# Row broadcasts issued by SyncE instead of ScalarE, and one pair of modulation products moved from the first attention into its projection

## What was changed

The broadcasts of the rows of pairs 1, 2 and 3 are issued by SyncE, in the order of its loads: that of pair 1 ahead of pair 3's weights, that of pair 2 after two attention weights of layer 1, that of pair 3 after layer 1's feed-forward bias. Pair 3's sixteen products leave unit 25 of the first attention; eight of them go into each of the two places of the projection where three fill-in products stood. Pair 3's rows get a buffer of their own (a part of `otok`).

```diff
 BETWEEN0 = [(3, "pm", 1, 0), (4, "pm", 1, 1), (6, "mx", 2), (9, "ms", 2),
-            (14, "mx", 3), (22, "mx", 4), (23, "pk", 0), (25, "ms", 3),]
-ROWS_OUT0 = {8: 1, 10: 2, 26: 3}
-ROWS_TO_ALL0 = {11: 1, 13: 2, 29: 3}
+            (14, "mx", 3), (22, "mx", 4), (23, "pk", 0)]
+ROWS_OUT0 = {8: 1, 10: 2}
...
-    add("pk0.1", "T", 2)
+    add("pk0.1", "T", 2), add("ms3", "T")
...
-        modraw = [raw[:, 0, :], raw[:, 1, :], spare, spare, spare, spare]
+        modraw = [raw[:, 0, :], raw[:, 1, :], spare, otok[:, 1, 0:HALF], spare, spare]
...
             sp.dma_start(maskk_f[:, :], t["maskk"]).then_inc(ld["consts"], 16)
+            rows_to_all(sp, 1)
             load_pair(3)
             sp.dma_start(wk1[:, :, :], chunks(t["wk1"])).then_inc(ld["kvq1"], 16)
             sp.dma_start(wq1[:, :, :], chunks(t["wq1"])).then_inc(ld["kvq1"], 16)
+            rows_to_all(sp, 2)
             sp.dma_start(wv1[:, :, :], chunks(t["wv1"])).then_inc(ld["kvq1"], 16)
...
             row_to_all(bias[:, :], t["b1"], ld["bias1"])
+            rows_to_all(sp, 3)
             load_pair(4)
...
-                if n > 2:
-                    act.wait_ge(ld[f"put{n - 1}"], 16)
+                if n > 3:
+                    act.wait_ge(ld["put2" if n == 4 else "put4"], 16)
...
                 if u in ROWS_OUT0:
                     rows_out(act, ROWS_OUT0[u])
-                if u in ROWS_TO_ALL0:
-                    rows_to_all(act, ROWS_TO_ALL0[u])
                 if u == 20:
                     raw_values("pv0.0", 0)
+            act.wait_ge(ld["put1"], 16)
             raw_values("pv0.1", 1)
             for i in range(2):
                 filled(act, f"tr0.{i}")
                 copy(oT0[0:H0 * HD0, i * HALF:(i + 1) * HALF], f"tr0.{i}", bank(f"tr0.{i}")[0:H0 * HD0, 0:HALF])
+            mod_rows(3)
+            rows_out(act, 3)
             carried(0)
...
                 mm.then_inc(fill(job), 1)
-                keep_clock("h1.1", 3)
+                mod_sum(3, (2 * i, 2 * i + 1))
                 for q in (2 * i, 2 * i + 1):
```

## The program it belongs to

```python
mod = (silu(c) @ wmod).reshape(B, 6, 1, -1)        # six rows of 512 for each layer
sa, ca, ga, sb, cb, gb = (mod[:, i] for i in range(6))
ga, gb = bounded(ga), bounded(gb)                  # sign(g) * max(|g|, 0.25)
h = layernorm(x) * (1 + ca) + sa
x = x + ga * attention(h)                          # layer 0: 8 heads of 8, no mask
h = layernorm(x) * (1 + cb) + sb                   # layer 1: 32 heads of 16, causal
x = x + gb * ffn(h)                                # base product + low-rank experts
```

## The kernel as it stood

| what | value |
|---|---|
| median of 3 runs | 225.59 us |
| the profiled execution's own time | 225.89 us |
| its span, slowest core (core 1) | 223.8 us |
| spans of the eight cores | 219.5 to 223.8 us |
| busy: PE / DVE / ACT / POOL | 89% / 53% / 42% / 36% |

### Its profile

How to read it: one execution, slowest core, us unless ns; L and a number is a source line. 1 busy time by engine, 2 the same in 40 slices (tenths; PEclk the granted TensorE clock), 3 DMA queues, 4 the chain that set the end, 5 groups by cost and what they waited for, 6 DMA issues and landing times. The chain is left out here.

```text
span 223.8 us, 3841 instructions; the slowest of 8 cores (219.5 to 223.8 us)
## 1 busy us (share of the span) xinstructions
PE 199.2 (89%) x1430; PEld 133.6 (60%) x1430; DVE 118.7 (53%) x343; ACT 93.2 (42%) x177; POOL 79.9 (36%) x110
## 2 busy tenths in 40 slices
PE   3879999964999999998899699989898899899994
PEld 3745674422434568977697587565565556547782
DVE  2612897661339089589841476556776421137442
ACT  4914775514376221200212443468646368611110
POOL 7700003200089966404310000607999900113400
PEclk9999999996599999999999859999999999999999
DMA  7997795899930550190159000037000020000002
GB/s 167 268 293 274 249 324 182 242 254 236 213 114 3 129 203 0 29 346 0 50 104 346 23 0 3 0 62 267 4 0 3 1 95 3 0 3 0 0 0 94
DMA packets 13907, 25.64 MB, mean 115 GB/s; under 512 B 2029, under 2 KB 5121, under 8 KB 13890
## 3 DMA queue, kind: packets, MB, share of 16 engines
q1 hardware_dynamic: 13146, 23.82, 35.2%
q10 hardware_dynamic: 744, 1.59, 3.1%
HBM read 24.34 MB, written 0.54 MB: 111 GB/s over the span
## 5 line engine op out<-in xcount | busy, mean ns | idle before, releaser
L794 ACT ACTIVATE PR<-K 128x512 f32<-128x512 f32 (+2 forms) x48 | 24.2, 527 | 14.6 <-PE K L1549 14.1
L929 DVE TENSOR_REDUCE mpad<-X 128x1 f32<-128x512 f32 x32 | 20.8, 686 | 14.8 <-PE X L1223 14.8
L1526 PE MATMUL X<-KS,QS 96*128 96x512 f32 (+1 forms) x64 | 21.9, 405 | 5.0 <-DVE mpad L1067 4.2
L699 ACT ACTIVATE PR<-K 128x512 f32<-128x512 f32 x32 | 18.6, 598 | 15.2 <-PE K L1241 7.6
L1067 DVE CUSTOM_DVE_ANT_0 war<-X,maskq 128x384 f32<-128x384 f32 (+3 forms) x32 | 15.0, 489 | 12.7 <-PE X L1526 12.6
L1547 PE MATMUL K<-QS,KS 128*128 128x512 f32 (+2 forms) x48 | 18.8, 414 | 0.0
L1067 DVE CUSTOM_DVE_ANT_0 wqk<-X,maskq 128x512 f32<-128x512 f32 (+3 forms) x32 | 15.0, 489 | 6.3 <-PE X L1526 6.2
L1241 PE MATMUL K<-QS,KS 128*128 128x512 f32 x32 | 15.9, 512 | 1.6 <-ACT QS L645 1.6
L1526 PEld LDWEIGHTS X<-KS,QS 96*128 96x128 f32 x64 | 11.8, 211 | 8.7 <-DVE mpad L1067 7.4
L1155 PE MATMUL K<-ident 128*128 128x128 f32 x64 | 11.0, 329 | 3.4 <-POOL mpad L477 3.4
L513 POOL TENSOR_TENSOR wo<-wo,gate 128x512 f32<-128x512 f32 (+1 forms) x5 | 6.3, 1276 | 21.6 <-DMA gate<-mod_rows 21.6
(11 more groups left out here) (285 smaller groups left out, 444.7 us busy)
## 6 DMA issues: line engine op xcount, KB each, us to landing
wmod<-in_wmod SPq DMA_DIRECT2D x10, 1024.0 KB, 11.6
wmod<-in_wmod SPq DMA_DIRECT2D x4, 512.0 KB, 8.9
x<-in_x SPq DMA_DIRECT2D x4, 256.0 KB, 3.5
wbase<-in_wbase SPq DMA_DIRECT2D x1, 1024.0 KB, 13.4
wq<-in_wq SPq DMA_DIRECT2D x1, 1024.0 KB, 15.1
wo<-in_wo SPq DMA_DIRECT2D x4, 256.0 KB, 12.8
wmod<-mod_rows ACTq DMA_DIRECT2D x2, 512.0 KB, 7.4
wbase<-in_wW SPq DMA_DIRECT2D x1, 1024.0 KB, 5.3
```

What stands on the lines that cost most here:

```text
L699: act.activation(pr_slots[:, u % PR_SLOTS, :], bank(f"e0.{u}")[:, :], ACT.Exp).then_inc(drain(f"e0.{u}"), 1)
L794: act.activation(PR[:, kh % 2, o:o + w], bank(f"e1.{u}")[:, 0:w], ACT.Exp, scale=HD1 ** -0.5)\
L929: dve.tensor_reduce(maxima_of(s % 2, 0)[:, qt, k:k + 1], bank(job)[:, :], AX.X, ALU.max).then_inc(drain(job), 1)
L1526: mm = pe.matmul(bank(job)[:, o:o + w], QS[0:STACK, g, pr, tq, :], KS[0:STACK, 2 * g + k, 0:w], start=True, stop=True)
```

## Expected

TensorE sets the pace of the first attention until ScalarE's waits stall it, with GpSimd's gate work needing to start earlier too. Sum: 225.6 - 9 (stall) - 1.3 (moved products) + 1.3 (GpSimd or late landing) = 216.6 us, range 213.5 to 220.5.

## Timing with the edit

The kernel now needs 4.1% less time.

The kernel after took 218.81 us (median of 4 runs, 215.97 to 220.34) against 225.76 us of the kernel before: ratio 0.9589, 95% interval 0.948 to 0.9698, so 4.1% faster. In some executions, whatever the kernel, some cores show a lower clock and the time is longer; every ratio here leaves such runs out (220.11 and 220.34 us of the kernel after), which is why it is lower than the quotient of the medians. The profiled execution took 215.97 us; its spans are 213.1 to 213.8 us over the cores, where the kernel before had 219.5 to 223.8.

What follows compares the result with a forecast made beforehand.

Steps and rivals of the forecast that it cites:

- The cost of the stall: First attention: ScalarE's waits on row writes cost TensorE 3.5 us idle plus 5.4 us at half clock, about 9 us.
- GpSimd starts early enough: GpSimd's gate work before the projection must start some 9 us earlier; gates land near 51 us, 11 us earlier: enough.
- The moved products: Pair 3's products: 1.93 us off the attention, about 0.3 us lost per lot in the projection; net gain 1.3 us.
- GpSimd's chain or a late landing: Added 1.3 us to the sum, for GpSimd's gate work or one core's gates landing late.
- The strongest way to slower: Pair 2's rows, queued behind over 3.7 MB, land near 80 us; projection waits ten us; 228 us. Slower: chance 0.04.

Runs made afterwards that it cites:

- the late broadcasts: The kernel before with ScalarE's issues of the broadcasts of pairs 1 and 2 moved from units 11 and 13 to 19 and 22: 229.78 us, ratio 1.0143.

## Review

### Why the prediction was right, and where a step missed

The forecast was 216.6 us, a gain of 9.2 us. The interval of the ratio puts the kernel after at 0.948 to 0.970 of 225.76 us, that is 214.0 to 218.9; the best execution took 215.97.

**The main cause.** In the kernel before, ScalarE waited in the first attention for the 4 KB row writes ahead of its broadcasts, TensorE ran dry behind it, and the broadcast of the gates landed at 62.33 us in core 1, the slowest, with 18 us of GpSimd work behind it that the projection needs. After the change ScalarE waits for neither write, and the gates land at 48.62 us, 13.7 us earlier. The two limits stood close together: in the kernel before the first feed-forward product came 8.93 us behind the end of the attention on cores 0, 3 and 4, and 21.3 us behind the landing of the gates on the other five. So both had to move.

The runs bear this out. With the broadcasts issued by SyncE as in the kernel after, and pair 3's products left where they were, the kernel took 217.56 us (0.9622 of before), nearly the whole gain. With ScalarE's two broadcast issues merely moved from units 11 and 13 to units 19 and 22, ScalarE no longer waited for these writes and the attention ended 5.1 us earlier in the mean of the cores, but the gates landed at 62.3 to 64.6 us (57.7 to 62.3 before) and the kernel took 229.78 us, more than before. With pair 3's loads held back but the broadcast issued by ScalarE, later and beside them, the gates landed at 55 to 56 us and the kernel took 222.01. In both, the first feed-forward product came 21.3 to 22.4 us behind the gates on every core, whatever the end of the attention. With the whole change it took 215.97 us in the profiled execution, and the gates, 25.2 to 26.7 us ahead, no longer set the time. No run has the gates early with ScalarE still waiting; that it would not have been enough is read from cores 0, 3 and 4, where the end of the attention set the time (core 3 was the second slowest, 223.3 us).

**The cost of the stall, forecast at 9 us: right for the slowest core, but split wrongly.** It was put together as 3.5 us of idle and 5.4 us lost to half the granted clock. From the last scores before the stall (47.73) to the value products at 62.52 the kernel before needed 14.8 us in core 1; the same work after runs from 47.40 to 53.48, 6.1 us, at a granted clock of 1.00. The difference is 8.7 us. But behind the idle 5.1 us were lost (10.84 us instead of 5.75), and of these 1.58 us were idle again, behind ScalarE's second wait; the clock took at most 3.5 us. In the kernel before:

```profile
55.75 0.79 PE L1241 MATMUL K<-QS,KS 128*128 128x512 f32 x1 [1.58 <-ACT QS L645]
```

Over the cores the stall was smaller: with the broadcasts changed and pair 3's products back in the attention, the attention ended 6.1 us earlier in the mean than in the kernel before. The time is that of the slowest core, so core 1 was the right one to read.

**GpSimd starts early enough: right, and by more than forecast.** The forecast was a landing near 51 us: older loads in the queue through near 46, the row write with them, and 5 us for the broadcast. The loads were through earlier. In core 1 the DMA engines were busy for 0.16 of the time from 38 to 40 us and 0.06 from 40 to 42, and the write was waited out at 42.12, 1.66 us after its issue began. The broadcast took 6.5 us, more than forecast, and the gates landed at 48.62. GpSimd then waited 4.36 us for VectorE instead of the other way round.

**The moved products, forecast at a net 1.3 us, partly taken by GpSimd: this step missed.** The attention did lose 1.93 us of products: it ends 11.1 us earlier, 8.7 from the stall, 1.9 from them and the rest from an earlier start. The two lots in the projection cost 0.7 us in all (6.30 instead of 5.63 us from the first transposes to the next ones), and 0.9 us against the 5.37 that every core needed with the fill-in products put back; 0.6 was forecast. But what took the rest was VectorE, not GpSimd's chain. VectorE's eight small compares now fell beside GpSimd's products of some 1.3 us, where most had stood beside its casts of 0.6 us, and took 5.78 us instead of 3.00; the second division of the strips came late, and TensorE idled 2.02 us. At the first feed-forward product 8.4 us were left of 11.1. The forecast looked at each engine's own chain and not at which operations would now run side by side. Its sum took 1.3 us off for the moved products and put 1.3 us back for GpSimd's chain or a late landing, for which it had no row and of which neither came; VectorE took about as much, so that the total stood here by luck. With pair 3's products back in the attention and the broadcasts left as they are the kernel took 217.56 us (0.9622 of before, against 0.9589): the moved products are worth nothing that can be told in the kernel's time. Moved by themselves, with the broadcasts of pairs 1 and 2 on ScalarE, they left it at 225.17 us at best, as before.

**What made the profiled sum come out near the forecast all the same.** The profiled spans of the slowest cores differ by 10.0 us, 1.6 more than the 8.4. Those 1.6 us lie at the start of the second attention, which the change does not touch: between the same two products the kernel before takes 9.33 us and the kernel after 7.67. First before, then after, core 1:

```profile
126.65 0.64 PE L1526 MATMUL X<-KS,QS 96*128 96x512 f32 x2 [0.78 <-ACT vals L645]
...
135.98 0.50 PE L1526 MATMUL X<-KS,QS 96*128 96x128 f32 x2 [0.17 <-DVE mpad L1067]
```

```profile
118.25 0.64 PE L1529 MATMUL X<-KS,QS 96*128 96x512 f32 x2 [0.79 <-ACT vals L647]
...
125.92 0.50 PE L1529 MATMUL X<-KS,QS 96*128 96x128 f32 x2 [0.17 <-DVE mpad L1070]
```

The granted clock of core 1 is 0.83 over 120 to 140 us before and 1.00 after. Other cores of the kernel after do have a low clock there (core 4: 0.79 from 120 to 130 us), and cores 2 and 3 of the kernel before don't. In the mean of the cores the stretch from the first feed-forward product to the end took 139.6 us before and 139.4 after. So these 1.6 us are luck of the execution and no gain of the change. Why some cores fall there and others don't stays open.

**The strongest way to slower did not come.** Pair 2's rows were feared to land after the projection wants them. Their broadcast was issued at 50.50 us, and VectorE's first use of them, at 71.09, waited for nothing.

### What to carry to other kernels

A stall can hide under another chain. Before a wait is taken away, find what the work behind it needs next and when that comes: here issuing the broadcast later, so that ScalarE need not wait, shortened the attention by 5 us and made the kernel 1.4% slower, and removing the wait together with an earlier broadcast made it 4.1% faster. A small transfer that starts a long chain is to be issued before the megabytes that can wait, not beside them and not behind them. And when stages are shortened, check which operations of VectorE and GpSimd now coincide.

### What the runs showed of the hardware

**A 4 KB write was over in 1.7 us or in 9.8 us, by the loads around it.** With the older loads nearly through and nothing new put on the queues the row write was over 1.66 us after its issue began, and within 1.7 us on all eight cores. With pair 3's 2 MB issued 4.4 us before it, on another engine's queue, it took 9.8 us in core 1 of the kernel before (6.2 to 10.9 over the cores). In the kernel after, pair 2's write, issued at 44.30 beside the same loads, was waited out only at 50.50, 6.2 us. The 0.5 MB broadcast of the gates took 5.7 to 6.5 us over the cores when it was issued ahead of the loads and 9.3 to 10.1 us beside them from the other queue. The Trainium skill, in "DMA: Bandwidth & Descriptors", section "Queues, rings and completion order", says that each DMA engine goes round between the queue rows that it has work for, a packet at a time; that a write on ScalarE's queue is slowed by loads on SyncE's agrees with it, but how long one turn takes no trace here shows.

**Small VectorE operations beside GpSimd.** The eight compares on 128x15 elements took 0.70 us with GpSimd idle, 3.00 us in the kernel before, mostly beside GpSimd's casts of 0.6 us, and 5.78 us in the kernel after, mostly beside its products of 1.27 to 1.43 us (both core 1). A single compare took 0.16 to 0.17 us when it waited for nothing; each slow one ended 0.03 to 0.04 us behind the end of the GpSimd instruction beside it. The timeline of VectorE with the late broadcasts, where GpSimd was waiting for the gates (core 5):

```profile
60.04 0.70 DVE L969 TENSOR_SCALAR onehot<-emapf 128x15 f32<-128x15 f32 x8
```

That is a factor of eight for the same eight instructions, while GpSimd's own four `w_lo` products took 5.01 us beside the casts and the first compares and 4.94 to 4.99 in the other two traces. The Trainium skill, in "SBUF — State Buffer", section "Who interferes with whom", says that casts and `tensor_scalar` can take a mode in which VectorE needs the port pair that it shares with GpSimd, which is locked for a whole instruction; the traces agree with that in that the loss falls on VectorE's short operations, each waiting behind a long one. Which mode these compares ran in no trace here shows.

**The granted clock fell around long idles of TensorE.** In core 1 of the kernel before TensorE idled 3.55 us and started again at 51.68; its granted clock was 1.00 from 51 to 52 us, 0.68 from 52 to 53, and at the lower of its two levels (0.50, 1.2 GHz) until 62. With the late broadcasts core 5 idled 8.92 us from 75.09 on; the clock was 1.00 from 76 to 78 us, 0.75 from 78 to 80, and 0.50 from 80 to 88, so that it fell within the idle and stayed low for at least 4 us after work had begun again at 84.01.
